# Token-shifted rows copied by ScalarE, query/key/value products in halves, and a new order of work on every engine of a six-layer attention kernel

## The diff under test

- YF is stored without the offset. For each unit ScalarE copies it into a new buffer YT, the upper half shifted by a column (`evac_y`), and the products read YT. The feed-forward's input XS is made the same way from YC (`skew`). VectorE's two additions to the residual are one instruction each in place of two on half the partitions.
- From the second unit on, each chunk is computed as two products of 256 columns in place of one of 512, which adds 12 matmuls to a step.
- The lists of all engines are reordered. On TensorE, the pieces that use the array in blocks stand together in fewer places.
- The first mask is written from float32 in place of bfloat16, and the reciprocal of the sums is written in place.

```diff
...
-CHUNKS = [(0, 0), (0, 1), (0, 2), (0, 3), (1, 0), (0, 4), (0, 5), (1, 4), (1, 1), (1, 5), (1, 2), (1, 3)]
+CHUNKS = [(0, 0), (0, 1), (0, 2), (0, 3), (1, 0), (0, 4), (1, 1), (0, 5), (1, 4), (1, 5), (1, 2), (1, 3)]
...
-        YF = sb("YF", [P, NB, SEQ + 1])
+        YF = sb("YF", [P, NB, SEQ])
+        YT = sb("YT", [P, SEQ])
...
-        XS = sb("XS", [P, 2, SEQ + 1])
+        YC = sb("YC", [P, 2, SEQ])
+        XS = sb("XS", [P, SEQ])
...
             def step(n):
                 turn(n - 1, 2)
+                project(n - 3, 0)
                 qkv(n, 0)
+                project(n - 3, 1)
                 turn(n - 1, 3)
+                qkv(n, 1)
                 sims(n - 1, 0, 0)
-                project(n - 3, 1)
-                qkv(n, 1)
                 sims(n - 1, 0, 1)
                 sims(n - 1, 0, 2)
                 sims(n - 1, 0, 3)
                 qkv(n, 2)
+                turn_xs(n - 3)
                 turn(n - 1, 4)
+                qkv(n, 3)
                 turn(n - 1, 5)
-                turn_xs(n - 3)
-                qkv(n, 3)
                 turn(n - 1, 6)
                 ffn_out_mm(n - 4)
                 qkv(n, 4)
                 attend(n - 2, 0, 0)
                 sims(n - 1, 1, 0)
                 attend(n - 2, 0, 1)
-                sims(n - 1, 1, 1)
                 qkv(n, 5)
+                turn_xn(n - 3)
                 qkv(n, 6)
                 turn(n - 1, 7)
-                turn_xn(n - 3)
                 qkv(n, 7)
+                sims(n - 1, 1, 1)
+                attend(n - 2, 1, 0, 0)
                 sims(n - 1, 1, 2)
+                attend(n - 2, 1, 0, 1)
                 sims(n - 1, 1, 3)
-                attend(n - 2, 1, 0)
+                attend(n - 2, 1, 1)
                 qkv(n, 8)
                 qkv(n, 9)
                 ffn_in_mm(n - 3, 0)
+                qkv(n, 10)
                 ffn_in_mm(n - 3, 1)
-                attend(n - 2, 1, 1)
-                qkv(n, 10)
+                turn(n, 0)
                 qkv(n, 11)
+                turn(n, 1)
                 ffn_in_mm(n - 3, 2)
-                turn(n, 0)
-                turn(n, 1)
-                project(n - 2, 0)
...
                 if i == 0:
-                    if n < NB:
-                        pe.wait_ge(yf_in, n + 1)
-                    else:
-                        pe.wait_ge(y_ready, n + 1)
+                    pe.wait_ge(yt_ready, n + 1)
                     pe.wait_ge(wqkv_in, 16 * 3 * (layer(n) + 1))
                 if n == 0 and i < 2:
                     pe.wait_ge(f_x1, NB - 1 + i)
                 bank_read(pe, n, i - 2)
-                mm(KB[i % 2][:, :], YF[:, n % NB, t * P:(t + 1) * P], Wqkv[:, layer(n) % 2, c * CH:(c + 1) * CH],
-                   start=True, stop=True).then_inc(chunk_mm, 1)
+                width = SEQ if n else CH
+                for f0 in range(0, CH, width):
+                    last = mm(KB[i % 2][:, f0:f0 + width], YT[:, t * P:(t + 1) * P],
+                              Wqkv[:, layer(n) % 2, c * CH + f0:c * CH + f0 + width], start=True, stop=True)
+                last.then_inc(chunk_mm, 1)
...
-                pe.wait_ge(yc_ready, q + 1)
+                pe.wait_ge(xs_ready, q + 1)
                 pe.wait_ge(yf_in, NB)
                 if live(q - 1):
                     pe.wait_ge(u_done, 3 * (q - 1) + 3)
                 for t in range(TILES):
-                    last = tr(M1[:, t * P:(t + 1) * P], XS[:, q % 2, t * P:(t + 1) * P], ident[:, :])
+                    last = tr(M1[:, t * P:(t + 1) * P], XS[:, t * P:(t + 1) * P], ident[:, :])
...
-                f(YF[LO, b, 0:SEQ], (M0, M1)[b % 2][LO, 0:SEQ], ACT.Copy)
-                f(YF[HI, b, 1:SEQ + 1], (M0, M1)[b % 2][HI, 0:SEQ], ACT.Copy).then_inc(yf_in, 1)
+                f(YF[:, b, :], (M0, M1)[b % 2][:, 0:SEQ], ACT.Copy).then_inc(yf_in, 1)
...
             def step(n):
+                evac_turned(n - 2, 7)
+                square(n - 1, 5)
+                evac_v(n - 1, 1)
                 roots(n - 1, 0)
+                evac_o(n - 3, 1)
+                evac_v(n - 1, 2)
+                evac_v(n - 1, 3)
                 exps(n - 2, 1)
-                evac_v(n - 1, 3)
                 gelu(n - 4, 0)
                 gelu(n - 4, 1)
-                evac_o(n - 3, 1)
                 square(n - 1, 6)
-                premask(n - 1, 0)
                 evac_turned(n - 1, 0)
                 square(n - 1, 7)
                 gelu(n - 4, 2)
+                evac_y(n)
                 evac_turned(n - 1, 1)
+                premask(n - 1, 0)
+                square(n, 0)
                 evac_turned(n - 1, 2)
-                square(n, 0)
+                roots(n - 1, 1)
                 evac_turned(n - 1, 3)
-                roots(n - 1, 1)
                 square(n, 1)
+                skew(n - 3)
                 square(n, 2)
                 evac_turned(n - 1, 4)
+                square(n, 3)
                 evac_turned(n - 1, 5)
                 evac_turned(n - 1, 6)
-                square(n, 3)
                 premask(n - 1, 1)
                 square(n, 4)
                 exps(n - 1, 0)
                 normalize_xs(n - 3)
                 evac_o(n - 2, 0)
                 evac_v(n, 0)
-                evac_turned(n - 1, 7)
-                evac_v(n, 1)
-                evac_v(n, 2)
                 evac_xn(n - 3)
...
+            def evac_y(n):
+                if not live(n):
+                    return
+                if n < NB:
+                    act.wait_ge(yf_in, n + 1)
+                else:
+                    act.wait_ge(y_ready, n + 1)
+                after(act, chunk_mm, 12 * n)
+                f(YT[0:D // 2, :], YF[0:D // 2, n % NB, :], ACT.Copy)
+                f(YT[D // 2:D, 1:SEQ], YF[D // 2:D, n % NB, 0:SEQ - 1], ACT.Copy).then_inc(yt_ready, 1)
...
+            def skew(q):
+                if not live(q):
+                    return
+                act.wait_ge(yc_ready, q + 1)
+                after(act, xs_mm, q)
+                f(XS[0:D // 2, :], YC[0:D // 2, q % 2, :], ACT.Copy)
+                f(XS[D // 2:D, 1:SEQ], YC[D // 2:D, q % 2, 0:SEQ - 1], ACT.Copy).then_inc(xs_ready, 1)
...
-            dve.memset(YF[D // 2:D, :, 0:1], 0.0).then_inc(zeroed, 1)
-            dve.memset(XS[D // 2:D, :, 0:1], 0.0).then_inc(zeroed, 1)
+            dve.memset(YT[D // 2:D, 0:1], 0.0).then_inc(zeroed, 1)
+            dve.memset(XS[D // 2:D, 0:1], 0.0).then_inc(zeroed, 1)
...
             def step(n):
+                maxima(n - 2, 1)
+                squares_sum(n - 1, 5)
+                shifts(n - 2, 1)
+                turned(n - 2, 0)
+                sums(n - 2, 1)
+                inverse_sums(n - 2, 1)
+                gated(n - 4, 0)
+                gated(n - 4, 1)
+                rope(n - 1, 6)
                 squares_sum(n - 1, 6)
-                rope(n - 1, 6)
+                squares_sum(n - 1, 7)
                 turned(n - 2, 1)
-                squares_sum(n - 1, 7)
                 rope(n - 1, 7)
                 rope(n, 0)
-                gated(n - 4, 2)
                 squares_sum(n, 0)
                 add_heads(n - 3)
+                gated(n - 4, 2)
                 rope(n, 1)
                 maxima(n - 1, 0)
                 rope(n, 2)
@@ -878,28 +903,19 @@
                 squares_sum(n, 1)
                 rope(n, 3)
                 rope(n, 4)
+                sums(n - 1, 0)
                 squares_sum(n, 2)
-                sums(n - 1, 0)
+                squares_sum(n, 3)
+                add_ffn(n - 4)
+                squares_sum(n, 4)
                 inverse_sums(n - 1, 0)
-                squares_sum(n, 3)
-                squares_sum(n, 4)
-                add_ffn(n - 4)
-                maxima(n - 1, 1)
-                shifts(n - 1, 1)
                 rope(n, 5)
-                sums(n - 1, 1)
-                squares_sum(n, 5)
-                inverse_sums(n - 1, 1)
-                gated(n - 3, 0)
-                gated(n - 3, 1)
-                turned(n - 1, 0)
...
             def add_heads(m):
                 if not live(m):
                     return
                 dve.wait_ge(pj_mm, m + 1)
-                tt(XS[LO, m % 2, 0:SEQ], M0[LO, 0:SEQ], YF[LO, m % NB, 0:SEQ], ALU.add)
-                tt(XS[HI, m % 2, 1:SEQ + 1], M0[HI, 0:SEQ], YF[HI, m % NB, 1:SEQ + 1], ALU.add).then_inc(yc_ready, 1)
+                tt(YC[:, m % 2, :], M0[:, 0:SEQ], YF[:, m % NB, :], ALU.add).then_inc(yc_ready, 1)
...
                     return
                 dve.wait_ge(po_mm, q + 1)
                 dve.wait_ge(yc_ready, q + 1)
-                c = 1 if layer(q) < DEPTH - 1 else 0
-                tt(YF[LO, q % NB, 0:SEQ], M0[LO, 0:SEQ], XS[LO, q % 2, 0:SEQ], ALU.add)
-                tt(YF[HI, q % NB, c:c + SEQ], M0[HI, 0:SEQ], XS[HI, q % 2, 1:SEQ + 1], ALU.add).then_inc(y_ready, 1)
+                tt(YF[:, q % NB, :], M0[:, 0:SEQ], YC[:, q % 2, :], ALU.add).then_inc(y_ready, 1)
...
             def step(n):
```

(78 more changed lines are left out.)

## The program it belongs to

```python
for i in range(DEPTH):                      # 6
    x = attn_layer(shift_tokens(x), ...) + x
    x = ffn_layer(shift_tokens(x), ...) + x

def shift_tokens(t):                        # features 64..127 come from the token before
    a, s = jnp.split(t, 2, -1)
    s = jnp.pad(s, ((0, 0), (1, 0), (0, 0)))[:, :-1]
    return jnp.concatenate([a, s], -1)

def attn_layer(x, Wqkv, qs, ksc, Wo):       # 16 heads of 64
    q, k, v = jnp.split(x @ Wqkv, 3, -1)    # 128 -> 3 * 1024
    q, k = l2norm(q) * qs, l2norm(k) * ksc  # then rotary embedding of q and k
    out = local_attention(q, k, v)          # windows of 32 tokens, each sees itself and the one before
    return out @ Wo                         # 1024 -> 128

def ffn_layer(x, g, bln, W1, b1, W2, b2):   # layer norm, 128 -> 2 * 341, gelu gate, 341 -> 128
    ...
```

## Where the time went without the edit

| what | value |
|---|---|
| time, median of 3 runs | 1469.07 us (1467.88 to 1469.21) |
| the profiled execution's own time | 1468.57 us |
| its span | 1466.7 us |
| TensorE busy | 1430.6 us, 98% |
| VectorE busy | 1356.0 us, 92% |
| GpSimd busy | 1161.1 us, 79% |
| ScalarE busy | 1080.4 us, 74% |
| granted TensorE clock | 0.996 |
| chain that ended last | TensorE 93% of the span |
| one step, from `qkv(n, 7)` at 699.96 us to the next at 729.10 us | 29.14 us |
| waits of TensorE listed between 500 and 1000 us | none |
| ScalarE square of a chunk, 128x512 | 602 ns each |

### One profiled run, no edit

The page is one execution under the profiler, slowest core; times in us unless marked ns, Lnnn a source line. Parts: engine busy times, 40 slices in busy tenths (PEclk is TensorE's granted clock), DMA queues, the critical chain, the costliest instruction groups (busy, mean ns, idle before and its releaser), DMA issues.

```text
span 1466.7 us, 54795 instructions
## 1 busy us (share of the span) xinstructions
PE 1430.6 (98%) x23116; PEld 967.4 (66%) x23116; DVE 1356.0 (92%) x2281; ACT 1080.4 (74%) x1859; POOL 1161.1 (79%) x1206
## 2 busy tenths in 40 slices
PE   8889999999999999999999999999999999999986
PEld 5356666666666666666666666666666666666665
DVE  7899999999999999999999999999999999999973
ACT  4577787777777777777787777777777777787762
POOL 4788887888888778878888888888878878887860
PEclk9999999999999999999999999999999999999999
DMA  7012112111321121122112211311231121112112
GB/s 223 2 36 49 29 29 54 32 30 44 78 50 44 38 47 44 44 64 64 30 29 58 56 44 43 71 29 30 53 75 44 43 45 41 30 29 56 30 29 57
DMA packets 50604, 70.41 MB, mean 48 GB/s; under 512 B 9396, under 2 KB 24248, under 8 KB 50360
## 3 DMA queue, kind: packets, MB, share of 16 engines
q1 hardware_dynamic: 47528, 64.28, 19.1%
q10 hardware_dynamic: 2832, 2.62, 0.6%
HBM read 18.64 MB, written 1.05 MB: 13 GB/s over the span
## 4 chain that ended last, share of the span: by engine, by line
PE 93%; DVE 2%; ACT 2%; SPq 1%; DMA 1%; issue 1%; POOL 0%; POOLq 0%; DVEq 0%; ACTq 0%
PE KB L445 36%; PE M L547 12%; PE TQ L476 11%; PE TQ L531 10%; PE SP L499 10%; PE M L584 8%; PE M L597 4%; PE M L560 1%; PE M L568 1%; DMA mask<-in_c_mask 1%; DVE T L927 0%; ACT SQ L780 0%; DVE PT L909 0%; SPq L294 0%; DVE T L924 0%
## 5 line engine op out<-in xcount | busy, mean ns | idle before, releaser
L445 PE MATMUL KB<-Wqkv,YF 128*128 128x512 f32 x1152 | 587.7, 612 | 10.6 <-DVE T L927 10.1
L1104 POOL TENSOR_TENSOR T<-T 128x512 f32<-128x512 f32 x384 | 484.0, 1277 | 5.0 <-DVE T L927 4.9
L1115 POOL TENSOR_TENSOR T<-T,RN 128x512 f32<-128x512 f32 x384 | 393.1, 1045 | 87.8 <-ACT RN L711 87.3
L780 ACT ACTIVATE SQ<-KB 128x512 f32<-128x512 f32 x384 | 231.0, 602 | 210.2 <-PE KB L445 210.2
L924 DVE TENSOR_TENSOR T<-KB,TA 128x512 f32<-128x512 f32 x384 | 262.2, 683 | 24.6 <-ACT SQ L780 23.9
L445 PEld LDWEIGHTS KB<-Wqkv,YF 128*128 128x128 f32 x1152 | 191.5, 190 | 113.8 <-issue 69.7
L927 DVE TENSOR_TENSOR T<-KB,TB 128x512 f32<-128x512 f32 x384 | 261.0, 680 | 0.0
L476 PEld LDWEIGHTS TQ<-ident,T 128*128 128x128 f32 x1536 | 185.4, 141 | 114.5 <-issue 88.7
L938 DVE TENSOR_REDUCE SSQ<-SQ 128x8 f32<-128x512 f32 x384 | 248.8, 658 | 1.3 <-ACT SQ L780 1.3
L476 PE MATMUL TQ<-ident,T 128*128 128x128 f32 x1536 | 215.2, 273 | 1.8 <-issue 0.8
L499 PEld LDWEIGHTS SP<-KT,QT 64*32 64x32 f32 x12288 | 126.3, 105 | 95.8 <-issue 47.8
(11 more groups left out here) (80 smaller groups left out, 1677.8 us busy)
## 6 DMA issues: line engine op xcount, KB each, us to landing
PW<-PT SPq DMA_DIRECT2D x336, 128.0 KB
Wqkv<-in_L_ffn_Wqkv SPq DMA_DIRECT2D x15, 512.0 KB, 4.1
Wo<-in_L_ffn_Wo SPq DMA_DIRECT2D x6, 512.0 KB, 4.7
PW<-PT SPq DMA_DIRECT2D x48, 64.0 KB
W<-in_L_ffn_W SPq DMA_DIRECT2D x6, 341.0 KB
Wqkv<-in_L_ffn_Wqkv ACTq DMA_DIRECT2D x3, 512.0 KB, 10.9
T<-in_ctx ACTq DMA_DIRECT2D x4, 256.0 KB, 8.0
X<-in_x SPq DMA_DIRECT2D x4, 256.0 KB, 6.3
```

Source lines behind the costliest of these rows:

```text
L445: mm(KB[i % 2][:, :], YF[:, n % NB, t * P:(t + 1) * P], Wqkv[:, layer(n) % 2, c * CH:(c + 1) * CH], start=True, stop=True).then_inc(chunk_ ...
L780: f(SQ[:, i % SQS, :], KB[k % 2][:, :], ACT.Square).then_inc(sq_done, 1)
L1104: tt(v, v, T2[:, (8 * n + i) % T2S, :], ALU.add).then_inc(added, 1)
L1115: tt(v, v, wide(r.rearrange("p (h a) -> p h a", a=1), 2, DH), ALU.mult).then_inc(qk_ready, 1)
```

## Expected

The prediction took TensorE's list of matmuls to bound the kernel: 1469 us, less 19 for fewer changes of array use, plus 3 for more matmuls, gave 1453 us, range 1441 to 1466.

## Timing with the edit

New time over old: 0.9954, so close to no change.

The changed kernel takes 1464.83 us (median of 5 runs, 1461.04 to 1465.63), the kernel before, on the same chip, 1469.07 us (1467.88 to 1471.41). The ratio is 0.9954, with a 95% interval of 0.9936 to 0.9971. So it is faster by about half a per cent: the medians lie 4.2 us apart, the ratio makes it 6.8 us, where 16 us were forecast. The profiled execution took 1464.83 us.

The account below looks back on a forecast made before the run.

Parts of the forecast that it names:

- Bound by TensorE's list: Whole kernel: TensorE is busy 98% of the span and mid-run waits for nobody, so its list of matmuls sets a step.
- Ten changes between whole array and blocks cut to six, 0.1 us each: TensorE's list in each step: four changes of array use fewer, 0.1 us each over 48 steps, save 19 us.
- Changes between the two block forms cost nothing: TensorE's block pieces: more changes between the two block forms cost nothing that the timeline shows.
- Halves cost 0 to 3 us: Query/key/value products on TensorE: 12 matmuls more a step cost at most 0.06 us a step, 0 to 3 us in all.
- Start and tail "a microsecond or two": The two ends of the run: start and tail lose a microsecond or two.
- The copy of YT fits: ScalarE's copy between one step's last chunk and the next's first: about 3.4 us available, it should just fit.

## Looking back

### Why the prediction was right in direction and four times too large

**The cause of the outcome.** The new order takes 0.22 us off each of the 43 full steps, those in which the pipeline is full (28.92 to 28.70 us in the mean, 9.4 us in all), and in the profiled executions the two ends, where it fills and drains, took 5.8 us more. That leaves 4 us of 1469. The forecast was 16 us: 19 us from fewer changes of array use, less 3 us for more matmuls. In the 43 steps the fewer changes were worth 17 us (0.39 each; the forecast had counted all 48 steps), but cutting an `attend` piece in two took 6 us back (0.15 each) and the halved products 2.6 us (0.06 each); steadier steps gave 1.7 us.

**Bound by TensorE's list: right.** In the middle of the run TensorE waits for no other engine, before and after. Relieving VectorE (92% to 90% busy) was worth nothing there: with the residual stored shifted as before, so that ScalarE's copies go and VectorE has its half additions back (93% busy), and with eight idle matmuls put in front of everything, a step takes 28.69 us and the kernel 1462.65, against 28.70 and 1464.83 of the changed kernel; their intervals overlap (0.9928 to 0.9964 and 0.9936 to 0.9971 of before).

**Ten changes between whole array and blocks cut to six, 0.1 us each: right.** A chunk of the query/key/value products ahead of blocks takes 0.09 us more than one among whole-array pieces, a chunk behind them 0.10 us more, so four changes fewer are 0.39 us a step. With one block piece moved out again, which makes eight changes instead of six, the step grew by 0.20 us and the time to 1473.88 us, slower than before the change. The Trainium skill, "TensorEngine Tiling (Array Packing)", section "Key Properties", says that a change of the tiling mode drains TensorE. The trace shows a price that fits, 0.09 us into blocks and 0.10 us out of them; it does not show the drain itself.

**"Changes between the two block forms cost nothing": this step failed.** The new order cuts one `attend` piece of 32 matmuls in two and sets a `sims` piece between them. The pieces of 16 take 0.48 us each, where the piece of 32 took 0.81: some 0.15 us more in each step. With that piece whole again and nothing else changed, the step fell to 28.57 us and the kernel to 1456.15 us, 0.9893 of before. It was read as zero because the old pieces took the same time whatever stood next to them; but as two sizes show, each contained the price once: if 32 matmuls take 0.81 us and 16 take 0.48, then, if time goes by the number of matmuls, 0.15 us of either belong to no matmul. The price comes with the separate `attend` piece and not with a `sims` piece beside it: in the kernel before, the `attend` piece between two whole-array pieces takes 0.82 us as well (lines below, 706.15 to 706.97 us), and `sims` pieces of 32 and 64 matmuls take 0.38 and 0.79. Why `attend` pays it was not tested.

```profile
704.33 1.89 PE L584 MATMUL M<-XNT,W 128*128 128x256 f32 x8
706.15 0.89 PE L531 MATMUL TQ<-PW,V 64*64 64x96 f32 x32
706.97 1.98 PE L445 MATMUL KB<-Wqkv,YF 128*128 128x512 f32 x4
...
725.97 0.72 PE L499 MATMUL SP<-KT,QT 64*32 64x64 f32 x32
726.62 1.98 PE L445 MATMUL KB<-Wqkv,YF 128*128 128x512 f32 x4
```

**Halves cost 0 to 3 us: right for the columns, blind for the rest.** A chunk in halves takes about 0.005 us more, 0.05 to 0.06 us a step. But TensorE's instructions arrive in packets of 256, and with 512-column products, 975 instructions a step, the borders of the packets wander through the step; at some of those that fall into a block piece TensorE stops, for up to 1.3 us. With 512-column products in the new order the median step is 28.64 us and the mean 28.85, and the kernel takes 1469.79 us; the old order with the same 975 instructions lost only 0.05 us a step. That this is because the block pieces of the new order stand together was not tested. With halves a step has 1023 instructions, the borders move by one instruction a step, and the mean is 28.70. In the old order the halves alone made the kernel 0.16% slower (1471.94 us). So the sum of the middle by these terms is -0.39 + 0.15 + 0.06 - 0.04 (steps are even now, mean over median, they lost 0.05 before and lose 0.01 now) = -0.22 us a step, as measured. The 29.14 us step read ahead of the prediction is one of the longest of the kernel before, whose median is 28.87 us: a `sims` piece of 32 matmuls takes 0.65 us there in place of 0.38 (725.97 to 726.62 in the lines above), at a packet border.

**Start and tail "a microsecond or two": this step failed in size.** They took 5.8 us more in the profiled executions, a third of the forecast gain. The six kernels run with the new lists, with or without ScalarE's copies, spend 227.8 to 232.2 us outside the 43 full steps; the kernel before and the one that has only the halves, both with the old lists, spend 223.0 and 222.0. But their clocks differ too: TensorE was granted the lower level, 1.2 GHz, for 12 to 13 us with the old lists and for 14 to 27 us with the new ones. With half of that taken off, as an estimate that gives the clock its largest share, the ends are 216 to 217 us with the old lists, 219 to 221 with the new lists and the copies, and 215 to 217 with the new lists and no copies. So the order alone is not shown to cost anything there beyond the clock; with the copies 2 to 5 us remain. The copies do delay the first product (it waits 2.62 us for YT and starts at 39.2 us, not 34.2), and the changed kernel has two stops at packet borders at its ends, 0.54 us at 102.8 us and 0.75 us at 1415.8 us, the kernel before one of 0.49 us at 119.0 us. The two of the changed kernel in its timeline:

```profile
102.79 2.63 PE L443 MATMUL KB<-Wqkv,YT 128*128 128x256 f32 x11 [0.54 <-issue]
...
1415.81 0.41 PE L498 MATMUL SP<-KT,QT 64*32 64x64 f32 x20 [0.75 <-issue]
```

How the loss divides between copies, order, stops and clock stays open.

**The copy of YT fits: right.** No step in the middle shows a wait for it.

### What to carry to other kernels

Where the busiest engine waits for nobody, an order of its work is priced by the engine's own gaps: take the time from start to start of the same piece with different neighbours, and take two sizes of the same piece to see what each separate piece costs, before pieces are cut to save a change elsewhere. A steady-state gain has to be set against what the change does where the pipeline fills and drains: here it was 9.4 us gained in the middle and 5.8 us lost at the ends. In a long unrolled program, look at stops without a releaser and count instructions between them: 32 instructions more at the very start saved 30 us here without touching the work.

### What the runs showed of the hardware that was not expected

TensorE stops at packet borders. Its instructions are loaded in packets of 256 (16.4 KB each), and the stops lie at the borders of these packets. In the middle of the run (150 to 1380 us) those listed as waits last up to 1.3 us and fell only into block pieces, where 64 instructions (32 matmuls and their weight loads) go by in 0.38 us (`sims`) or 0.81 us (`attend`); at 102.8 us the changed kernel has one of 0.54 us in a run of chunks. In the kernel with the residual stored shifted as before, without ScalarE's copies, which took 1492.94 us, the packet for such a border began to arrive 5.0 us after the start of the step's first projection, and the border came up at 6.8; before the stops set in, the same packet began at 1.8 us and the border at 6.5. Eight idle matmuls at the very start, 32 instructions, took the kernel from 1492.94 to 1462.65 us.

A border cost time where its packet began late. In the kernel of 1492.94 us all 27 stops between 150 and 1380 us stand at borders whose packet began 1.1 to 1.9 us before the border was due; at its 141 other borders there it began at least 4.0 us ahead. In the changed kernel it began at least 4.1 us ahead at every one of 171 borders, and in the kernel with the eight idle matmuls at least 2.8 us, and neither stops there. With 512-column products in the changed kernel it was 1.2 to 2.2 us at the stops and 2.2 us or more at the others.

The Trainium skill, "Runtime: NRT & Kernel Launch", section "Instruction fetch mechanics", gives refills in blocks of 16 KiB, 256 instructions, and calls the cost of crossing a block's border mostly hidden. The size agrees with the 16.4 KB per packet here. That it is hidden holds for the changed kernel, where the view of waits is empty between 150 and 1380 us, and not for the one of 1492.94 us, which stops 27 times there, for 21.5 us; the measurement decides.

One thing stays open: the changed kernel and the one of 1492.94 us have the same 49,432 instructions on TensorE, 1023 in each step, and borders at the same places of the list, and yet the same packet begins later in one of them. So the place of the border alone does not decide, and what moves the packet was not tested. The trace shows one thing that goes with it: the transfers PW<-PT are issued from 2.4 us after the step's first projection on, the early packets began ahead of them, and each of the 27 late ones began while they were running.
